# 32-row scores and tile maxima, four row groups side by side

## What was changed

Queries are kept as pairs: for each 32 rows (two heads) one copy holds the even head and zeros, the other the odd head and zeros. The products for maxima and scores take 32 rows each, and four of them, in the four row groups of the array, go to four different PSUM banks. The mask enters the maxima by a product of its own. Eight banks are now listed for the maxima of a tile: the fifth is `psB`, which the next tile's transposes write, so these wait for all maxima of the tile. K is kept in its two float16 parts, and VectorE copies a tile's parts to a fixed place (`k_cur`) ahead of its scores; this loop stands ahead of the distances in VectorE's program. The scores use four banks, and the product with V follows all eight groups of scores, as before. The core of the diff:

```diff
-        q_two = [sb(f"q_two_{part}", [P, NG, L], F16) for part in ("hi", "lo")]
-
-        q_diag = [sb(f"q_diag_{part}", [P, NG, GH, L], F16) for part in ("hi", "lo")]
-
-        q_max = sb("q_max", [P, NG, GH, L], F16)
-        k_max = sb("k_max", [P, KC, 2, P], F16)
+        q_pair = [sb(f"q_pair_{part}", [P, KC, 2, L], F16) for part in ("hi", "lo")]
+        k_now = sb("k_now", [P, KC, P], F16)
+        k_cur = sb("k_cur", [P, KC, 2, P], F16)
...
-        row_max = sb("row_max", [L, NH])
+        row_max = sb("row_max", [L, QUADS, NH])
...
-        a_banks = [*psS, psA, psG[1]]
-        s_banks = [*psS, psB]
+        a_banks = [*psS, psA, psG[1], psB, psG[0], *psS]
+        s_banks = [*psS, psB, psA]
...
+        def place(h):
+            return (h // (2 * HPT) * QUADS + h % HPT // 2) * GH + h // HPT % 2 * 2 + h % 2
...
+            pool.tensor_tensor(parity[:], head_rows[:, 0:2], head_rows[:, 2:4], ALU.add).then_inc(const_made, 1)
+            pool.wait_ge(const_made, 7)
+            pool.tensor_scalar(parity[:], parity[:], QK_UP / W_UP, None, ALU.mult).then_inc(const_made, 1)
...
-                for src in range(2):
-                    for dst in range(2):
-                        sc.activation(q_two[0][half_rows(dst), src::2, :],
-                                      q_bank[half_rows(src), 0:KC * L].rearrange("p (t l) -> p t l", l=L),
-                                      ACT.Copy, scale=QK_UP / W_UP).then_inc(q_hi_ready, 1)
+                for e in range(2):
+                    sc.activation(q_pair[0][:, :, e, :], q_bank[:, 0:KC * L].rearrange("p (t l) -> p t l", l=L),
+                                  ACT.Copy, scale=parity[:, e:e + 1]).then_inc(q_hi_ready, 1)
...
-                    for e in range(2):
-                        sc.activation(k_max[half_rows(1 - e), :, e, :], psB[half_rows(1 - e), HP:HP + P].unsqueeze(1).to_broadcast([P // 2, KC, P]),
-                                      ACT.Copy).then_inc(k_max_ready, 1)
+                    sc.activation(mask_row[:], psB[:, HP:HP + P], ACT.Copy).then_inc(mask_row_ready, 1)
                     sc.wait_ge(k_done, before + s + 1)
-                    for e in range(2):
-                        sc.activation(k_max[half_rows(e), :, e, :], psK[1][half_rows(e), :].rearrange("p (t n) -> p t n", n=P),
-                                      ACT.Copy, scale=QK_UP / W_UP).then_inc(k_max_ready, 1)
-                    for e in range(2):
-                        sc.activation(k_two[half_rows(e), bass.ds(s, 1), :, e, :].rearrange("p s t n -> p (s t) n"),
-                                      psK[1][half_rows(e), :].rearrange("p (t n) -> p t n", n=P),
-                                      ACT.Copy, scale=QK_UP / W_UP).then_inc(k_hi_ready, 1)
+                    sc.activation(k_now[:].rearrange("p t n -> p (t n)"), psK[1][:], ACT.Copy, scale=QK_UP / W_UP).then_inc(k_now_ready, 1)
...
+            def query_rests(c):
+
+                v.wait_ge(q_hi_ready, c * 2 + 2)
                 for e in range(2):
-                    for j in range(GH):
-                        v.tensor_scalar(q_max[half_rows(e), e::2, j, :], q_two[0][half_rows(e), e::2, :], head_rows[half_rows(e), j:j + 1], None,
-                                        ALU.mult).then_inc(q_max_ready, 1)
-
-            def query_leads_diag(c):
-
-                v.wait_ge(q_hi_ready, c * KC + KC)
-                for j in range(GH):
-                    v.tensor_scalar(q_diag[0][:, :, j, :], q_two[0][:], head_rows[:, j:j + 1], None, ALU.mult).then_inc(q_diag_hi_ready, 1)
-
-            def query_rests(c):
-
-                v.wait_ge(q_hi_ready, c * KC + KC)
-                for src in range(2):
-                    for dst in range(2):
-                        v.scalar_tensor_tensor(q_two[1][half_rows(dst), src::2, :],
-                                               q_bank[half_rows(src), 0:KC * L].rearrange("p (t l) -> p t l", l=L), QK_UP / W_UP,
-                                               q_two[0][half_rows(src), src::2, :], ALU.mult, ALU.subtract).then_inc(q_lo_ready, 1)
-
-            def query_rests_diag(c):
-                v.wait_ge(q_lo_ready, c * KC + KC)
-                for j in range(GH):
-                    v.tensor_scalar(q_diag[1][:, :, j, :], q_two[1][:], head_rows[:, j:j + 1], None, ALU.mult).then_inc(q_diag_lo_ready, 1)
-
-
-            v.wait_ge(const_made, 6)
-            queries(0)
+                    v.scalar_tensor_tensor(q_pair[1][:, :, e, :], q_bank[:, 0:KC * L].rearrange("p (t l) -> p t l", l=L), parity[:, e:e + 1],
+                                           q_pair[0][:, :, e, :], ALU.mult, ALU.subtract).then_inc(q_lo_ready, 1)
...
                     for g in range(NG):
                         v.wait_ge(a_done, (before + s) * NG + g + 1)
-                        v.tensor_reduce(tile_max[:, g * GH:g * GH + GH], a_banks[g % len(a_banks)][0:L, :].rearrange("p (h n) -> p h n", h=GH),
+                        v.tensor_reduce(tile_max[:, g * GH:g * GH + GH], a_banks[g][0:L, :].rearrange("p (h n) -> p h n", h=GH),
                                         AX_X, ALU.max).then_inc(max_done, 1)
-                        if g == len(a_banks) - 1:
-
-                            for e in range(2):
-                                v.wait_ge(k_hi_ready, (before + s) * 2 + e + 1)
-                                v.scalar_tensor_tensor(k_two[half_rows(1 - e), bass.ds(s, 1), :, e, :].rearrange("p s t n -> p (s t) n"),
-                                                       psK[1][half_rows(e), :].rearrange("p (t n) -> p t n", n=P), QK_UP / W_UP,
-                                                       k_two[half_rows(e), bass.ds(s, 1), :, e, :].rearrange("p s t n -> p (s t) n"),
-                                                       ALU.mult, ALU.subtract).then_inc(k_ready, 1)
+                        if g == QUADS - 1:
+
+                            v.wait_ge(k_now_ready, before + s + 1)
+                            v.scalar_tensor_tensor(k_two[:, bass.ds(s, 1), :, 1, :].rearrange("p s t n -> p (s t) n"),
+                                                   psK[1][:].rearrange("p (t n) -> p t n", n=P), QK_UP / W_UP, k_now[:],
+                                                   ALU.mult, ALU.subtract).then_inc(k_ready, 1)
+                            v.tensor_copy(k_two[:, bass.ds(s, 1), :, 0, :].rearrange("p s t n -> p (s t) n"), k_now[:]).then_inc(k_ready, 1)
                     v.wait_ge(max_done, (before + s + 1) * NG)
                     v.wait_ge(row_max_clear, b + 1)
-                    v.tensor_tensor(row_max[:], row_max[:], tile_max[:], ALU.max).then_inc(row_max_ready, 1)
+                    v.tensor_tensor(row_max[:], row_max[:], tile_max[:].unsqueeze(1).to_broadcast([L, QUADS, NH]), ALU.max).then_inc(row_max_ready, 1)
...
+                v.tensor_scalar(neg_maxT[:], psK[1][:, 0:L], -1.0, None, ALU.mult).then_inc(neg_max_ready, 1)
+                n, before = tiles_of(v, b)
+                with v.Fori(0, n) as s:
+                    at = before + s
+
+                    v.wait_ge(s_done, at * NG)
+                    v.wait_ge(k_ready, at * 2 + 2)
+                    v.tensor_copy(k_cur[:].rearrange("p t e n -> p (t e n)"), k_two[:, bass.ds(s, 1), :, :, :].rearrange("p s t e n -> p (s t e n)")
+                                  ).then_inc(k_cur_ready, 1)
...
-                    v.tensor_tensor(near[:, i, lower:D], strips[i], psA[:, lower:D], ALU.subtract).then_inc(near_ready, 1)
+                    v.tensor_tensor(near[:, i, lower:D], strips[i], sq_half[:, lower:D], ALU.subtract).then_inc(near_ready, 1)
...
+                        if part == 1:
+                            pe.wait_ge(max_done, at * NG)
...
+                    for p in range(2):
+                        if p == 1:
+                            pe.wait_ge(q_lo_ready, (b + 1) * 2)
+                            pe.wait_ge(max_done, at * NG + 2)
+                        for r in range(QUADS):
+                            nc.tensor.matmul(a_banks[p * QUADS + r][0:L, :].rearrange("p (h n) -> p h n", h=GH), hide[quad(r), :],
+                                             mask_row[quad(r), :].unsqueeze(1).to_broadcast([VC, GH, P]), start=True, stop=False, skip_group_check=True)
                         for j in range(GH):
-                            last = nc.tensor.matmul(scores[0:L, j * P:j * P + P], q_max[:, g, j, :], k_max[:, g // 2, g % 2, :], start=True, stop=True)
-                        last.then_inc(a_done, 1)
-                        if g == len(a_banks) - 1:
+                            for r in range(QUADS):
+                                last = nc.tensor.matmul(a_banks[p * QUADS + r][0:L, j * P:j * P + P], q_pair[0][quad(r), 2 * p + j // 2, j % 2, :],
+                                                        k_now[quad(r), 2 * p + j // 2, :], start=False, stop=j == GH - 1, skip_group_check=True)
+                                if j == GH - 1:
+                                    last.then_inc(a_done, 1)
```

(135 more changed lines are left out.)

## What the kernel has to compute

```python
Q = (x @ Wq.T + bq).reshape(B, L, NH, HD); K, V from ctx in the same way   # NH = 32, HD = 16
scores = einsum('blhd,bvhd->bhlv', Q, K) / sqrt(HD)
scores = where(mask != 0, scores, -inf)
ctx_out = einsum('bhlv,bvhd->blhd', softmax(scores), V).reshape(B, L, H)
points = layernorm(x + ctx_out @ Wo.T + bo) * ln_g + ln_b
idx = top 8 of -(distances between the 512 channels of ctx)     # per batch
for i in range(4):
    p = leaky_relu(points)
    g = p gathered at idx (8 neighbours)
    points = (w_i @ p + sum over neighbours of w_i @ g) / 9 + points
```

## Where the time went without the edit

| | before |
|---|---|
| median of 3 runs | 566.02 us |
| profiled execution, its own time | 564.93 us |
| its span | 563.2 us |
| granted TensorE clock, mean over the span | 0.985 of full speed |
| PE busy | 523.2 us (93%), 6128 matmuls |
| DVE busy | 357.6 us (63%) |
| ACT busy | 256.2 us (45%) |
| POOL busy | 167.0 us (30%) |
| chain that ended last | PE 72%, issue 11%, DVE 8%, ACT 2%, POOL 2%, DMA 2% |

### One profiled run, no edit

How to read it: one execution, slowest core, us unless ns; L and a number is a source line. 1 busy time by engine, 2 the same in 40 slices (tenths; PEclk the granted TensorE clock), 3 DMA queues, 4 the chain that set the end, 5 groups by cost and what they waited for, 6 DMA issues and landing times.

```text
span 563.2 us, 16199 instructions
## 1 busy us (share of the span) xinstructions
PE 523.2 (93%) x6128; PEld 394.1 (70%) x6129; DVE 357.6 (63%) x807; ACT 256.2 (45%) x476; POOL 167.0 (30%) x175
## 2 busy tenths in 40 slices
PE   2997969999899999999999999999999999999976
PEld 1675848767678677875777577757775777767755
DVE  3456773765776857068576757675867587764464
ACT  5154546631666314773157315731673156412631
POOL 9700044612440111533163316330642064011000
PEclk9997979999999999999999999999999999999989
DMA  8940003120410300033022303130313030000000
GB/s 284 326 125 2 0 1 110 34 110 1 126 31 0 113 1 15 20 118 112 0 86 66 112 0 91 62 112 0 103 50 112 0 118 24 1 1 15 2 1 16
DMA packets 18666, 35.20 MB, mean 62 GB/s; under 512 B 1660, under 2 KB 1760, under 8 KB 18636
## 3 DMA queue, kind: packets, MB, share of 16 engines
q1 hardware_dynamic: 18444, 34.73, 19.1%
q10 hardware_dynamic: 192, 0.05, 0.0%
HBM read 33.14 MB, written 1.64 MB: 62 GB/s over the span
## 4 chain that ended last, share of the span: by engine, by line
PE 72%; issue 11%; DVE 8%; ACT 2%; POOL 2%; DMA 2%; ACTq 1%; DVEq 1%; POOLq 0%; SPq 0%
PE psS L1094 9%; PE psB L1075 9%; PE psK L1094 9%; PE psK L1203 5%; PE psA L1063 5%; PE psS L1352 3%; DVE tile_max L874 3%; PE psS L1302 3%; PE psK L1212 3%; PE psK L1316 2%; PE psG L1039 2%; PE psK L1320 2%; PE psS L1306 2%; DMA ctx<-in_ctx 2%; PE psA L1269 2%
## 5 line engine op out<-in xcount | busy, mean ns | idle before, releaser
L423 POOL TENSOR_TENSOR ctx_lo<-ctx,ctx_hi 128x1536 f16<-128x1536 f32 (+2 forms) x35 | 87.8, 2525 | 30.6 <-ACT ctx_hi L523 30.6
L482 POOL TENSOR_TENSOR diag<-near,ident_half 128x128 f32<-128x128 f32 x32 | 19.4, 610 | 165.6 <-ACT near L552 165.6
L560 ACT ACTIVATE u_hi<-psA 128x400 f16<-128x400 f32 x28 | 14.1, 504 | 82.3 <-PE psA L1063 82.3
L1094 PE MATMUL psK<-ctx_hi 128*128 128x512 f16 (+1 forms) x154 | 50.2, 326 | 0.1
L1094 PE MATMUL psK<-ctx_hi,ctx_lo 128*128 128x512 f16 (+1 forms) x154 | 50.2, 326 | 0.0
L1094 PE MATMUL psK<-ctx_lo,ctx_hi 128*128 128x512 f16 (+1 forms) x154 | 50.1, 326 | 0.0
L812 DVE TENSOR_TENSOR u_lo<-psA,u_hi 128x400 f16<-128x400 f32 x28 | 16.1, 574 | 46.4 <-ACT u_hi L560 46.4
L874 DVE TENSOR_REDUCE tile_max<-psS 100x4 f32<-100x512 f32 x48 | 30.9, 686 | 21.0 <-PE psS L1234 20.4
L676 ACT ACTIVATE probs<-psS,mask_cur 128x400 f32<-128x400 f32 x72 | 39.9, 595 | 9.2 <-PE psS L1306 9.2
L1094 PE MATMUL psS<-ctx_hi 128*128 128x384 f16 (+1 forms) x154 | 38.4, 272 | 0.0
L1094 PE MATMUL psS<-ctx_hi,ctx_lo 128*128 128x384 f16 (+1 forms) x154 | 38.3, 272 | 0.0
(11 more groups left out here) (315 smaller groups left out, 1411.8 us busy)
## 6 DMA issues: line engine op xcount, KB each, us to landing
ctx<-in_ctx SPq DMA_DIRECT2D x23, 768.0 KB, 4.7
ctx<-in_ctx SPq DMA_DIRECT2D x7, 512.0 KB
xq<-in_x SPq DMA_DIRECT2D x8, 200.0 KB
xr<-in_x SPq DMA_DIRECT2D x8, 200.0 KB
out<-pts SPq DMA_DIRECT2D x8, 200.0 KB
ctx<-in_ctx SPq DMA_DIRECT2D x21, 72.0 KB
k_stash<-in_L_xattn_Wq SPq DMA_DIRECT2D x1, 1024.0 KB, 12.0
k_stash<-in_L_xattn_Wk SPq DMA_DIRECT2D x1, 1024.0 KB, 14.2
```

The costliest lines, as they stand in the source:

```text
L423: pool.tensor_tensor(ctx_lo[0:rows, i + t0:i + t1, :], landing(c, o)[0:rows, t0:t1, :], ctx_hi[0:rows, i + t0:i + t1, :], ALU.subtract).th ...
L482: pool.tensor_tensor(diag[:, i * P:i * P + P], strips[i][:, 0:P], ident_half[:], ALU.mult).then_inc(diag_ready, 1)
L1094: last = nc.tensor.matmul(strip_banks[k % 2][:, 0:D - k * P], left[:, c, k * P:k * P + P], right[:, c, k * P:D], start=i + j == 0, stop=False)
```

## Forecast, written ahead of the run

It took TensorE to bound the kernel where the change acts. Attend saving 6 us, project saving 5 and waits for the maxima costing 7 summed to -4 us, or 562 us, with 80% between 551 and 575.

## Measured

The edit cost 5.9% of the run time.

The changed kernel takes 599.15 us (median of 4 runs, 598.62 to 600.27) against 566.24 us for the kernel before on the same chips: a ratio of 1.0593 (95% interval 1.0559 to 1.0627), 33 us slower. The profiled execution took 598.62 us, its span is 596.8 us and its mean granted TensorE clock 0.939 (before: 563.2 us and 0.985).

The account below looks back on a forecast made before the run.

Parts of the forecast that it names:

- That the 32-row products run side by side, and that a tile of attention then costs 6.4 us in place of 7.1: Attend: if four row groups run together, scores stream a third of the columns; ScalarE then limits a tile, 6.4 against 7.1 us.
- That attend as a whole saves 6 us: Attend, whole kernel: shorter tiles, with part of the gain lost in one-tile batches, save 6 us.
- That VectorE's distances end last in one-tile batches, and only "part" of the gain is lost: Attend, five one-tile batches: VectorE's distances end last, so part of the gain is lost; no separate size given.
- That the passage between tiles goes from 9.3 to about 10.7 us because the transposes wait for the last maxima: Project, between tiles of one batch: transposes into psB come about 2.2 us late; four such passages lose 6 us.
- The end of batch 0, put at 1 us: Project, batch 0: its end waits for the maxima, losing 1 us more.
- That projecting saves 0.7 us in a batch's last tile: Project, last tile of a batch: maxima's products lose 0.9 us of TensorE, about 0.7 us remains, some 5 us in all.
- That the query copies which VectorE and ScalarE shed lie off the path: VectorE and ScalarE drop some microseconds of query copies per batch, but off the path, so no gain was counted.
- The way to the other side: Scores: non-overlapping 32-row weight loads cost some 45 ns per product; kernel about 574 us. Slower by over 0.5%: chance 0.29.

## Looking back

### Why the prediction was wrong

It forecast 562 us, in a range of 551 to 575, with faster as the likeliest case; the kernel took 599.15 us. The cause, in one place: the change puts VectorE's work on TensorE's path, between two tiles and ahead of the scores, and GpSimd holds part of it. With the fifth group of maxima moved out of the bank that the next tile's transposes write, the kernel took 586.7 us; with VectorE's copy of the keys left out as well (later tiles of a batch are then scored with the first tile's keys), 572.3 us; and with the subtractions that GpSimd runs during attention cut to one column in 512 on top, 557.0 us, 9 us below the 566 us of the kernel before (where that cut alone gains nothing: 568.6 us). The half clock that follows idle stretches is contained in these numbers.

**That the 32-row products run side by side, and that a tile of attention then costs 6.4 us in place of 7.1.** The first half is right, the second over-sized. Four products of 200 columns start within 0.02 us of each other and the next four 0.09 us later; the products of the first four banks all start within 0.7 us. The tiles of the three-tile batch start 6.7 us apart in the changed kernel: 0.9 us until the first exp, 4.1 us for the eight, 1.7 us behind them, where I had 0.7, 4.2 and 1.4. A tile gains 0.4 us, not 0.7. The Trainium skill, page "TensorE: Matmul & The Clock Gate", section "Part 3: Packing small matmuls — row/col tiling", says that such products at different row groups run concurrently; the trace agrees.

**That attend as a whole saves 6 us.** This step failed, by what it left out. From the transpose of a batch's row maxima to the next batch's first transposes (in the last batch, to the end) the changed kernel took 23 us more over the eight batches, and everything else 10 us more, where the forecast had 6 less and 2 more. It had no term for VectorE's copy of each tile's keys, though the copy stands in the diff between `neg_maxT` and the scores. Where GpSimd is idle it takes 0.43 us, behind 1.25 us for the loop's start; in the five one-tile batches it took 1.77 to 2.31 us, since it began under a GpSimd subtraction of 3.09 us and ended with it. TensorE waited 2.2 us and the granted clock then fell from 1.00 to 0.50, so that the tile took 8.8 us. With the copy alone left out, the kernel took 589.0 us. It shows that an operation that is small in the sum of busy times can be the one that everything waits for.

**That VectorE's distances end last in one-tile batches, and only "part" of the gain is lost.** The order was right, the size not. The change lets these subtractions read their second operand from SBUF (`sq_half`), where they read the PSUM bank `psA`, because the scores now need that bank. While GpSimd subtracts, the 128x512 one takes 3.58 us; with its operand in PSUM, in the kernel before, it took 0.69 us beside the same GpSimd subtractions. With the copy taken out alone the kernel took 589.0 us, not the 575 I expected of it, because TensorE then waited up to 2.2 us for the reciprocal behind these distances and the clock fell there. The Trainium skill, page "SBUF — State Buffer", section "Who interferes with whom", states that a VectorE instruction with two SBUF inputs contends with a GpSimd instruction that reads SBUF, that a copy in a two-port mode contends with GpSimd too, and that an instruction with at most one SBUF input, outside these modes, doesn't. The traces agree: with all work kept and GpSimd's subtractions moved behind the first distances, two subtractions with both inputs in SBUF took 2.10 and 2.99 us while GpSimd ran, and the one between them with an input in PSUM 0.41 us; that kernel took 597.1 us, so moving the collision gained some 2 us. Of the 15 us that the cut of GpSimd's subtractions brought (572.3 to 557.0), 7 are TensorE's waits for the reciprocal (8.2 to 1.0 us); the rest goes with the clock, for a reason not shown. This bears on the prediction: I listed the query copies that VectorE sheds and did not look at where its other operands had moved.

**That the passage between tiles goes from 9.3 to about 10.7 us because the transposes wait for the last maxima.** The mechanism is right, and the term was too small. The idle was 2.9 us (I had the transposes about 2.2 us late), and the products behind it ran at about half clock (sixteen in 1.91 us, 1.05 before), so the pitch was 12.6 us. I had priced the wait and not the half clock behind it; the kernel before had neither there. The end of batch 0, put at 1 us, lost 2.6 us (TensorE waits 6.1 us for the maxima there, 3.5 before). With another bank the pitch is 8.8 us and the kernel 12 us faster: the wait cost more than the 7 us allowed for it.

**That projecting saves 0.7 us in a batch's last tile.** About right: from a one-tile batch's first transposes to the transpose of the row maxima took 39.6 us before and 39.0 after. Between tiles, with the wait moved off the transposes, the pitch fell by 0.5 us.

**That the query copies which VectorE and ScalarE shed lie off the path.** No run tests it. In all, VectorE was busy for 21 us less and ScalarE for 44 us less, and the kernel was slower.

**The way to the other side.** I named slow loading of 32-row weights, with 574 us. The kernel did end on that side, but not for that reason: with the three obstacles gone these products are part of a kernel that is 1.5% faster than before (interval 1.0 to 2.0%). That is about 9 us, where the forecast's terms for attention and projection were 6 and 5; but that kernel also leaves out the copy and most of a GpSimd stage, so the two aren't the same sum.

Left open: why the clock falls behind the 1.16 us wait for exp in some batches and not in others, and how much of each step is clock and how much is idle time. An estimate of the whole, from span and mean granted clock: the part of the span that is missing from full clock is 36 us in the changed kernel (596.8 us at 0.939) and 8 us before (563.2 us at 0.985), so at most 28 of the 33 us go with the clock.

### What to carry to other kernels

When a change moves an operand or a buffer, cost the engine that isn't the subject of the change as well: ask which operations of VectorE now stand between two of TensorE's, which of them now read two SBUF operands or copy SBUF to SBUF, and whether GpSimd is running then. A freed bank is not free if the next iteration's first writer uses it. And when two obstacles stand one behind the other, removing the first gives back only the distance to the second: remove both before judging either.

### What the runs showed of the hardware

- A VectorE operation that GpSimd held here waited for one GpSimd instruction, not for GpSimd to go idle: of two subtractions back to back, the first, which ended at 359.3, held the copy (ended at 359.60), and the second, which ended at 362.55, the distances (ended at 363.10).
- GpSimd itself was hardly slowed: its pair of subtractions took 6.3 to 6.6 us in the changed kernels and 6.19 us before.
- In the changed kernel TensorE's granted clock was 0.50 from 360.0 to 366.5 us, behind a wait of 2.22 us in attention, and from 172.5 to 175.5 us, behind a wait of 2.92 us in projection. With the wait between tiles moved, that stretch ran at 1.00. In attention the clock still fell with the copy out, behind a wait of 2.25 us for the reciprocal.
